# Holding five attention jobs back behind the experts, and normalising the second layer's tokens in three parts

## The chip, the cores and the metric

The kernel runs on one core of a Trainium2 chip, in one launch. The metric is the device time of that launch in microseconds (us). The core has five engines with a program each: TensorE (PE, with its weight loads shown apart as PEld), VectorE (DVE), ScalarE (ACT), GpSimd (POOL) and SyncE (SP), which here only issues transfers. They wait for each other through semaphores.

## The reference

Two layers over 16 sequences of 256 tokens of 128 numbers, all in float32. Layer 0 adds two branches that both read the normalised tokens; layer 1 reads the normalised sum.

```python
xn = _layernorm(x)
x = x + _L0_attn_ref(xn, Wq, Wk, Wv) + _L0_ffn_ref(xn, ...)
#   _L0_attn_ref: 16 heads of 8, softmax attention
#   _L0_ffn_ref:  h = x + attention(layer_norm(x)) (16 heads of 8, with biases and w_o),
#                 then h + moe_ff(layer_norm(h)): 8 experts 128 -> 512 -> 128, top 2
xn = _layernorm(x)
x = x + _L1_attn_ref(xn, P_q, P_k, P_v, P_o) + _L1_ffn_ref(xn, gate_w, w1, w2)
#   _L1_attn_ref: 16 heads of 64; the diagonal of a causal softmax weighs the values
#   _L1_ffn_ref:  16 experts 128 -> 256 -> 128, top 2, a capacity of 640 tokens each
```

## The kernel before

The 4096 tokens lie as 32 tiles of 128 tokens (`NT` = 32) in `X`; `XN` and `YN` hold normalised tokens, `HB` the inner sum of the feed-forward branch.

**The 16-head jobs.** Both 16-head attentions of layer 0 run as one row of 32 jobs (`JOBS`), one job per sequence: 0 to 15 for the feed-forward branch, 16 to 31 for the attention branch (`attention(1)`). A job has 8 units. In unit u of job n, PE computes the transposed scores of job n (L1421), the plain scores of job n+2 (L1401), whose row maxima DVE takes (`reduce`, L871), and the values of unit u-1 (L1436) from the exponentials that ACT makes (L588). Beside the units a job prepares job n+3: PE turns its tokens and projects them (L1380, L1385), ACT keeps the result in `qk`, POOL splits it in a high and a low part (`split`, L444 and L446), and SP copies these over in three transfers (`send_rows`, L267). PE may not start the plain scores of a job whose rows have not landed.

**Experts of layer 0.** When the routing of job 16 to 20's time is known, POOL scatters the 32 tiles of `YN` twice (64 indirect transfers, L424) to `xg`, in order of the expert slots. Before the change it issues eight of them ahead of each of the splits 24 to 31. After job 28 (`JOBS - 3` is 29) PE, ACT, DVE and SP go through 40 steps of 256 slots: SP loads the step's tokens and weights (L293, L296, L299) and stores its result to `yg` (L306); the step's bias is added from `b2all` (L981), which is loaded at the start of the kernel.

**Held jobs and gathers.** Jobs 29, 30 and 31 run after the experts. Meanwhile POOL gathers the experts' results back, again 64 indirect transfers (L433) through eight buffers `got`, and DVE adds each into `X` (`combine`, L1008), with the statistics of a tile after its second one (L776). In the held jobs DVE adds four of them in every second unit, and waits for each in its program's order; the rest follow job 31. SP loads the four weights of layer 1's attention (`praw`, `kraw`, `oraw`, `Pv`) once 12, 28 and 44 of the additions are done (L348, L349); ACT scales and rounds them (L690 to L693), POOL makes the low parts after its last gather (L501, L503), DVE those of `Pv` (L1322, L1324); PE turns `oraw` (L1667).

**Into layer 1.** `layer_norm` waits for all 32 tiles' statistics and normalises them on DVE (L782 to L807). Then `route(1)`: for each of eight groups of four tiles PE transposes (L1631), ACT copies (L681), PE multiplies with the gate (L1643) and DVE keeps the logits (L1038). The first transposes of layer 1's attention (L1679) follow.

The engines' programs are written out by hand; nothing is reordered by a scheduler.

## Time and profile before

| | us |
|---|---|
| median of 3 runs | 1324.62 (1323.48 to 1337.08) |
| the profiled execution | 1316.63 |
| its span | 1314.9 |
| PE busy in the span | 1171.5 (89%) |
| DVE, ACT, POOL busy | 865.5, 776.6, 542.5 |
| experts of layer 0, first transpose to last bias sum | 520.3 to 679.8 |
| held jobs on PE | 679.9 to 735 |
| last gather | 761.4 |
| layer 1's first transpose | 792.7 |

A page of the profile gives each engine's busy time and the span in 40 slices; the views behind it list single instructions in order of time, with the idle time ahead of each and who ended it in brackets. The granted clock of PE is a share of 2.4 GHz: 1.00 is 2.4 GHz, 0.50 is 1.2 GHz.

### The profile page before, as it was taken

The page shows a single profiled execution, that of the slowest core. Times are in us where ns is not written, and L with a number is a line of the kernel's source. Part 1 is how long each engine was busy: PE and PEld are TensorE (multiplying, and loading weights), DVE is VectorE, ACT ScalarE, POOL GpSimd, SP SyncE. Part 2 cuts the span into 40 slices and gives each one's busy share as a digit, 9 for nine tenths or more (in the row PEclk, how much of TensorE's full clock was granted, in tenths as well). Part 3 has the DMA queues.
Part 4 walks back from the last instruction along what each step waited for, and adds up shares of the span by engine and source line. Part 5 has one row for each costly group of instructions (what it writes and reads, how often), then busy time and mean ns, then how long its engine had stood idle before and what let it go on. Part 6 is the DMA issues. An engine that isn't in the chain of part 4 may idle for free.

```text
span 1314.9 us, 26374 instructions
## 1 busy us (share of the span) xinstructions
PE 1171.5 (89%) x9525; PEld 851.7 (65%) x9525; DVE 865.5 (66%) x1355; ACT 776.6 (59%) x1856; POOL 542.5 (41%) x558
## 2 busy tenths in 40 slices
PE   3899999999899999999979357699999899999998
PEld 2555555557455555989864156478888677778886
DVE  6877777775786786222226456886777433599997
ACT  3777667666465676434445314478777522577885
POOL 6123231152115764000017721347888400388884
PEclk9699999988686999999995656899999999999999
DMA  6133331110012233677743300000001365111110
GB/s 171 58 115 114 129 145 61 50 50 26 26 50 83 91 107 122 187 202 201 201 128 86 85 12 1 1 1 23 33 32 34 90 167 168 45 27 45 44 46 27
DMA packets 129095, 107.95 MB, mean 82 GB/s; under 512 B 19248, under 2 KB 112992, under 8 KB 128992
## 3 DMA queue, kind: packets, MB, share of 16 engines
q1 hardware_dynamic: 116912, 79.02, 20.5%
q0 software_dynamic: 11072, 27.28, 6.4%
q8 instruction: 66, 1.08, 0.3%
q10 hardware_dynamic: 1008, 0.26, 0.1%
q14 instruction: 37, 0.30, 0.1%
HBM read 49.38 MB, written 31.46 MB: 61 GB/s over the span
## 4 chain that ended last, share of the span: by engine, by line
PE 50%; DVE 23%; issue 9%; SPq 7%; POOL 5%; DMA 3%; ACT 3%; DVEq 0%; POOLq 0%; ACTq 0%
PE ps L1436 8%; PE ps L1421 5%; PE ps L1401 4%; DVE negm L871 4%; PE ps L1692 3%; PE ps L1782 3%; POOL got L433 3%; PE ps L1380 3%; PE ps L1769 3%; DVE num L1237 3%; PE ps L1748 3%; DVE nm L1231 2%; PE ps L1717 2%; DVE X L1273 2%; SPq L302 2%
## 5 line engine op out<-in xcount | busy, mean ns | idle before, releaser
L871 DVE TENSOR_REDUCE negm<-ps 128x4 f32<-128x1024 f32 x256 | 311.2, 1222 | 107.8 <-PE ps L1401 105.1
L588 ACT ACTIVATE probs<-ps 128x1024 f32<-128x1024 f32 x256 | 261.0, 1025 | 144.5 <-PE ps L1421 143.5
L433 POOL DMA_INDIRECT got<-yg,slot_from x128 | 122.2, 955 | 204.0 <-DMA yg<-ey 169.4
L1436 PE MATMUL ps<-probs,va 128*32 128x256 f32 x2048 | 181.4, 429 | 4.7 <-ACT probs L588 1.0
L1421 PEld LDWEIGHTS ps<-rows 32*128 32x128 f32 x1024 | 84.5, 203 | 127.5 <-issue 101.8
L724 ACT ACTIVATE EX<-ps,nm 128x256 f32<-128x256 f32 x256 | 118.0, 474 | 65.7 <-DVE nm L1231 64.5
L511 POOL TENSOR_TENSOR DG<-EX,ident 128x512 f32<-128x512 f32 x64 | 82.2, 1284 | 173.3 <-ACT EX L719 155.7
L1421 PE MATMUL ps<-rows 32*128 32x256 f32 x1024 | 140.8, 356 | 7.0 <-DVE negm L871 5.9
L1401 PE MATMUL ps<-rows 31*128 31x256 f32 x1024 | 120.3, 315 | 13.0 <-DVE negm L871 6.7
L444 POOL CAST nat<-qk 128x512 fp32r<-128x512 f32 x32 | 19.5, 611 | 262.3 <-ACT qk L566 137.3
L599 ACT ACTIVATE eg<-ps,b1T 128x256 f32<-128x256 f32 x160 | 62.8, 475 | 88.0 <-PE ps L1584 88.0
L1401 PEld LDWEIGHTS ps<-rows 31*128 31x128 f32 x1024 | 87.6, 206 | 27.1 <-DVE negm L871 8.8
L719 ACT ACTIVATE EX<-ps,nm 128x128 f32<-128x128 f32 x256 | 91.3, 383 | 15.6 <-DVE nm L1226 15.4
L513 POOL TENSOR_TENSOR DG<-EX,ident 128x512 f32<-128x512 f32 x64 | 83.6, 1307 | 40.6 <-ACT EX L724 40.0
L1231 DVE TENSOR_REDUCE nm<-ps 128x4 f32<-128x1024 f32 x64 | 78.1, 1220 | 18.9 <-PE ps L1720 18.4
L1717 PE MATMUL ps<-U 64*128 64x256 f32 x512 | 75.3, 414 | 10.4 <-ACT EX L724 10.3
L1595 PE MATMUL ps<-ew,eg 128*128 128x128 f32 x640 | 80.1, 278 | 2.5 <-DMA ew<-in_L_ffn_w_dram 2.1
L1436 PEld LDWEIGHTS ps<-probs,va 128*32 128x32 f32 x2048 | 42.9, 113 | 56.4 <-issue 38.5
L1595 PEld LDWEIGHTS ps<-ew,eg 128*128 128x128 f32 x640 | 74.6, 192 | 6.8 <-issue 4.8
L1237 DVE TENSOR_REDUCE num<-DG 128x8 f32<-128x1024 f32 x64 | 77.3, 1208 | 0.3
L1584 PE MATMUL ps<-exT,ew 128*128 128x256 f32 x320 | 75.8, 380 | 1.5 <-DVE exT L973 1.5
L424 POOL DMA_INDIRECT xg<-YN,slot_to x64 | 62.4, 975 | 20.0 <-issue 18.2
(255 smaller groups left out, 2423.8 us busy)
## 6 DMA issues: line engine op xcount, KB each, us to landing
rows<-nat SPq DMA_DIRECT2D x96, 256.0 KB, 3.0
ew<-in_L_ffn_w_dram SPq DMA_DIRECT2D x80, 256.0 KB, 2.9
xg<-zeros POOLq DMA_DIRECT2D x20, 512.0 KB, 3.3
ex<-xg SPq DMA_DIRECT2D x40, 128.0 KB, 2.2
yg<-ey SPq DMA_DIRECT2D x40, 128.0 KB, 2.1
ex<-xg SPq DMA_DIRECT2D x16, 320.0 KB, 3.5
yg<-ey SPq DMA_DIRECT2D x16, 320.0 KB, 2.8
ew<-in_L_ffn_w_dram SPq DMA_DIRECT2D x32, 128.0 KB, 3.1
```

What stands on the lines that cost most here:

```text
L433: pool.indirect_dma_start(out=got[n % 8][:, :], out_offset=None, in_=yg[l], in_offset=bass.IndirectOffsetOnAxis(ap=slot_from[:, k, t:t + 1 ...
L588: act.activation(probs[:, u % 2, :, :], turned_at(n, u).rearrange("p b (g q) -> p (b g) q", g=2), ACT.Exp, scale=SCALE).then_inc(s["exp_do ...
L719: last = act.activation(EX0[gp][:, i, :], early_at(i), ACT.Exp, bias=nm[gp][:, 0, i:i + 1], accum_out=den[p][:, 0, 4 * g + i:4 * g + i + 1])
L724: last = act.activation(EX1[gp][:, i, :], late_at(i), ACT.Exp, bias=nm[gp][:, 1, i:i + 1], accum_out=den[p][:, 1, 4 * g + i:4 * g + i + 1])
L871: dve.tensor_reduce(negm[n % 2][:, sq, :].rearrange("p (d r) -> p d r", d=2)[:, :, at:at + 2], plain_at(n, u).rearrange("p b (g k) -> p b ...
L1231: dve.tensor_reduce(nm[n % 2][:, 1, :].rearrange("p (c r) -> p r c", r=2), ps[:, 4:6, :].rearrange("p r (c k) -> p r c k", c=2), AX.X, ALU ...
L1237: dve.tensor_reduce(num[n // 4 % 2][:, :, 4 * g:4 * g + 4], DG[n % 2][:, :, :, :], AX.X, ALU.add).then_inc(s["diag_summed"], 1)
L1401: last = pe.matmul(dst[:, di, dg * S:(dg + 1) * S], rows[j][r, 2 * c + dg, 0, sq * P:(sq + 1) * P], rows[j][r, 2 * c + dg, 1, :], start=Tr ...
L1421: last = pe.matmul(dst[:, di, dg * S:(dg + 1) * S], rows[j][r, 2 * c + dg, 1, kt * P:(kt + 1) * P], rows[j][r, 2 * c + dg, 0, :], start=Tr ...
L1436: last = pe.matmul(pv_at[32 * x:32 * x + 32, c * S:(c + 1) * S], va[j][:, kt].rearrange("p a b e -> p (a b e)")[:, at:at + 32], probs[:, u ...
L1595: last = pe.matmul(ps[:, 6 + p, k * D:(k + 1) * D], ex[p]["g"][:, f, k * P:(k + 1) * P], ex[p]["w2"][:, f, :], start=(f == 0), stop=(f == ...
L1717: pe.matmul(late_at(2 * c + r), u[h, c, P:2 * P], u[h, 2 + c, :], start=(c == 0), stop=False)
```

## The change

It moves work, and computes nothing else.

- **Five jobs are held** (`HELD` = 5, `READY` = 26): jobs 27 to 31 follow the experts, not 29 to 31.
- **Scatters**: 14 ahead of split 24, then 10 ahead of each of the splits 25 to 29, not 8 ahead of each up to 31. Splits 30 and 31 now lie between the gathers, after number 6 and number 17.
- **Weights of layer 1's attention** are loaded to `YN` (free once it is scattered) right behind the first two expert steps' loads, with `b2all`, which leaves the loads at the start; POOL scales, rounds and splits them (seven instructions of 128x1024) during the experts. PE turns `oraw` between the experts and job 27, and ACT copies it there. DVE's and ACT's parts of this go.
- **The additions of the gathers** are spread over the held jobs by `added_by`: 13 in ten units from unit 3 on, 48 up to job 31's end, 16 behind it. `got` and the experts' `eg` move into `HB`.
- **Normalising in three parts**: tiles 0 to 15 in the held jobs (statistics in unit 28, then ACT normalises two tiles in each unit from 31 on), 16 to 23 and 24 to 31 in `route(1)`, where DVE's additions lie between the copies of the logits (`between`). `layer_norm` goes.

```diff
+    HELD = 5
+    READY = JOBS - HELD - 1
-        b2all = sb("b2all", [P, E0, D])
-        got = [sb(f"got{k}", [P, D]) for k in range(8)]
+        got = [HB[:, 20 + k, :] for k in range(8)]
+        b2all = YN[:, 24:32, :]
...
+        def added_by(v):
+
+            return min(max(13 * (v - 2) // 10, 0), TOP * NT)
+
+        A_END, B_END = NT // 2, NT - 8
+        ROOT_AT = next(v for v in range(UNITS * HELD) if added_by(v) >= TOP * A_END) + 1
...
-            for n in range(JOBS - 3):
+            for n in range(READY + 1):
                 job(n)
...
                 load_down(e, i)
+
+            sp.dma_start(b2all, A["L0_ffn_b2"].rearrange("(a e) d -> a e d", a=1).broadcast_to([P, E0, D])).then_inc(s["b2_loaded"], 16)
+            for dst, n in ((praw, "L1_attn_P_q"), (kraw, "L1_attn_P_k"), (oraw, "L1_attn_P_o")):
+                sp.dma_start(dst, A[n].rearrange("h d k -> d h k")).then_inc(s["p_loaded"], 16)
+            sp.dma_start(Pv[:, :].rearrange("d (h v) -> d h v", h=HEADS), A["L1_attn_P_v"].rearrange("h d v -> d h v")).then_inc(s["p_loaded"], 16)
...
+            first_split = JOBS // 2 + 8
+            for n in range(first_split, READY + 4):
+                share_of = 14 if n == first_split else -(-(TOP * NT - 14) // (READY + 3 - first_split))
+                for m in range(scattered, min(scattered + share_of, TOP * NT)):
                     scatter(0, YN, m)
...
             for p in range(2):
                 pool.wait_ge(e_stored[p], 16 * (STEPS0 // 2))
-            for n in range(TOP * NT):
-                gather(0, n)
+            left = READY + 4
+            for m in range(TOP * NT):
+                gather(0, m)
+                if left < JOBS and m == 6 + 11 * (left - READY - 4):
+                    split(left)
+                    left += 1
...
+            def root_x(r, a, b):
+                act.wait_ge(s["spread_ready"], r + 1)
+                act.activation(two[:, 2, a:b], two[:, 0, a:b], ACT.Sqrt).then_inc(s["root_ready"], 1)
+
+            def norm_x(t, shifts):
+
+                act.wait_ge(s["shift_ready"], shifts - 2)
+                act.activation(XN[:, t, :], X[:, t, :], ACT.Identity, scale=two[:, 4, t:t + 1], bias=two[:, 6, t:t + 1]).then_inc(s["xn_ready"], 1)
...
+                        v = UNITS * (n - READY - 1) + u
+                        if v == ROOT_AT:
+                            root_x(4, 0, A_END)
+                        if v > ROOT_AT + 2:
+                            for t in range(2 * (v - ROOT_AT - 3), min(2 * (v - ROOT_AT - 2), A_END)):
+                                norm_x(t, 5)
...
+                        v = UNITS * (n - READY - 1) + u
+                        if v >= 0:
+                            for m in range(added_by(v - 1), added_by(v)):
+                                combine(m)
+                        if v == ROOT_AT:
+                            spread_x(0, A_END)
+                        if v == ROOT_AT + 2:
+                            shift_x(4, 0, A_END)
...
+            def between(n):
+
+                end = TOP * NT
+                if n == 0:
+                    for m in range(added_by(UNITS * HELD - 1), TOP * B_END):
+                        combine(m)
+                    spread_x(A_END, B_END)
+                    for m in range(TOP * B_END, TOP * B_END + 2):
+                        combine(m)
+                    shift_x(5, A_END, B_END)
+                elif n < 4:
+                    for m in range(TOP * B_END + 3 * n - 1, TOP * B_END + 3 * n + 2):
+                        combine(m)
+                elif n == 4:
+                    for m in range(TOP * B_END + 11, end):
+                        combine(m)
+                    spread_x(B_END, NT)
...
+                    for t in range(B_END, NT):
+                        dve.tensor_scalar(XN[:, t, :], X[:, t, :], st[:, 0, t:t + 1], two[:, 4, t:t + 1], ALU.subtract, ALU.mult).then_inc(s["xn_ready"], 1)
```

POOL's program before, from split 30 on: the last eight scatters, split 31, the gathers in one row, and the two low parts behind them (`x64` is a count, the `xg` and `yg` are the slot tables in HBM).

```order
L444 CAST nat<-qk 128x2x256
L446 TENSOR_TENSOR nat<-qk,nat 128x2x256
L424 DMA xg<-YN,slot_to 10240x128 x8
L444 CAST nat<-qk 128x2x256
L446 TENSOR_TENSOR nat<-qk,nat 128x2x256
L433 DMA got<-yg,slot_from 128x128 x64
L501 TENSOR_TENSOR PkL<-kraw,PkH 128x1024
L503 TENSOR_TENSOR PqL<-praw,PqH 128x1024
```

The same place in the changed kernel, from its last ten scatters on (its lines are one to three further down; `got` is now called `HB`, `kraw` and `praw` are `YN`).

```order
L425 DMA xg<-YN,slot_to 10240x128 x10
L445 CAST nat<-qk 128x2x256
L447 TENSOR_TENSOR nat<-qk,nat 128x2x256
L501 TENSOR_SCALAR YN<-YN 128x1024
L502 CAST PkH<-YN 128x1024
L503 CAST PvH<-Pv 128x1024
L505 CAST PqH<-YN 128x1024
L508 TENSOR_TENSOR PkL<-YN,PkH 128x1024
L508 TENSOR_TENSOR PvL<-Pv,PvH 128x1024
L508 TENSOR_TENSOR PqL<-YN,PqH 128x1024
L434 DMA HB<-yg,slot_from 128x128 x7
L445 CAST nat<-qk 128x2x256
```

The weights moved from behind the gathers to ahead of them, and two splits from ahead of the experts into the gathers. On SP the loads stand behind those of the second expert step, and ahead of the third step's.

```order
L304 DMA ew21<-in_L0_ffn_w2_dram 128x4x128
L319 DMA YN<-in_L0_ffn_b2_dram 128x1024
L321 DMA YN<-in_L1_attn_P_q_dram 128x16x64
L321 DMA YN<-in_L1_attn_P_k_dram 128x16x64
L321 DMA YN<-in_L1_attn_P_o_dram 128x16x64
L322 DMA Pv<-in_L1_attn_P_v_dram 128x16x64
```

On DVE, unit 4 of job 28 in the changed kernel: `negm` are the row maxima of job 30, between them the additions of the gathers.

```order
L896 TENSOR_REDUCE negm0<-ps 128x2x2
L907 RECIPROCAL rec<-ps 128x32
L909 TENSOR_TENSOR o<-ps,rec 128x256
L1037 SCALAR_TENSOR_TENSOR X<-HB,tw,X 128x128
L807 BN_STATS stats<-X 128x6
L1037 SCALAR_TENSOR_TENSOR X<-HB,tw,X 128x128
L896 TENSOR_REDUCE negm0<-ps 128x2x2
```

In job 28 there was no addition before; now ten or eleven lie in each of the jobs 28 to 31.

## Rows read from the trace of the kernel before

**Rows 1.** Windows: stretch, length, busy time per engine with instructions, granted clock, DMA share, GB/s
```profile
477.00:490.70 13.70, 13.05 (x144) 7.61 (x144) 10.67 (x13) 9.46 (x13) 9.48 (x10) 1.00 0.30 99
...
527.00:677.00 150.00, 147.68 (x1001) 133.99 (x999) 36.78 (x77) 61.97 (x156) 0.00 (x0) 1.00 0.71 196
...
680.00:702.00 22.00, 15.64 (x130) 8.47 (x130) 15.56 (x29) 8.59 (x10) 14.89 (x16) 0.67 0.19 51
702.00:717.00 15.00, 14.41 (x98) 5.96 (x98) 7.09 (x22) 8.41 (x10) 11.34 (x13) 0.50 0.35 90
...
772.40:792.70 20.30, 19.98 (x97) 19.88 (x97) 7.81 (x33) 6.06 (x9) 0.00 (x0) 0.50 0.00 1
```

**Rows 2.** Timeline of POOL: start, length, engine, line, operation, idle before it and releaser
```profile
455.93 0.61 POOL L444 CAST nat<-qk 128x512 fp32r<-128x512 f32 x1 [1.61 <-ACT qk L566]
...
458.05 1.00 POOL L424 DMA_INDIRECT xg<-YN,slot_to  x1 [0.16 <-issue]
...
466.95 0.96 POOL L424 DMA_INDIRECT xg<-YN,slot_to  x1 [0.30 <-issue]
469.68 0.61 POOL L444 CAST nat<-qk 128x512 fp32r<-128x512 f32 x1 [1.77 <-ACT qk L566]
```

**Rows 3.** Timeline of SP, transfers issued around the experts' start
```profile
471.67 3.43 SPq L267 DMA_DIRECT2D rows<-nat  x3
...
499.51 1.92 SPq L267 DMA_DIRECT2D rows<-nat  x3
...
516.52 0.39 SPq L293 DMA_DIRECT2D ex<-xg  x1
...
523.45 0.38 SPq L293 DMA_DIRECT2D ex<-xg  x1
```

**Rows 4.** Timeline of PE, jobs and the experts' third transpose
```profile
478.02 0.50 PE L1401 MATMUL ps<-rows 31*128 31x256 f32 x4 [0.48 <-DMA rows<-nat]
...
526.17 0.38 PE L1575 MATMUL ps<-ident,ex 128*128 128x128 f32 x2
```

**Rows 5.** DMA view, issues of two weights: KB each, us from issue to landing
```profile
oraw<-in_L_attn_P_o_dram SPq DMA_DIRECT2D x1, 512.0 KB, 4.5
Pv<-in_L_attn_P_v_dram SPq DMA_DIRECT2D x1, 512.0 KB, 6.8
```

**Rows 6.** Timeline of DVE from the experts' last step
```profile
679.42 0.42 DVE L981 TENSOR_TENSOR ey<-ps,b2all 128x256 f32<-128x256 f32 x1 [3.14 <-PE ps L1595]
```

**Rows 7.** Timeline of POOL, first and last of 64 gathers, and the low part
```profile
682.54 1.01 POOL L433 DMA_INDIRECT got<-yg,slot_from  x1 [169.39 <-DMA yg<-ey]
...
761.45 0.95 POOL L433 DMA_INDIRECT got<-yg,slot_from  x1 [0.30 <-issue]
762.41 2.36 POOL L501 TENSOR_TENSOR PkL<-kraw,PkH 128x1024 fp32r<-128x1024 f32 x1
```

**Rows 8.** Timeline of DVE, additions of gathers and a tile's statistics
```profile
748.73 0.81 DVE L1008 SCALAR_TENSOR_TENSOR X<-got,tw,X 128x128 f32<-128x128 f32 x2
...
749.78 0.79 DVE L1008 SCALAR_TENSOR_TENSOR X<-got,tw,X 128x128 f32<-128x128 f32 x2
...
762.71 4.96 DVE L1008 SCALAR_TENSOR_TENSOR X<-got,tw,X 128x128 f32<-128x128 f32 x2 [0.50 <-DMA got<-yg,slot_from]
```

**Rows 9.** Timeline of PE, projections one job apart at the lower clock
```profile
389.15 2.07 PE L1380 MATMUL ps<-xT,wqkv 128*128 128x256 f32 x4
...
411.69 2.07 PE L1380 MATMUL ps<-xT,wqkv 128*128 128x256 f32 x4
```

**Rows 10.** Timeline of PE, held jobs and layer 1's first transpose
```profile
690.80 0.79 PE L1421 MATMUL ps<-rows 32*128 32x256 f32 x4 [5.58 <-DVE negm L871]
...
710.11 1.11 PE L1445 MATMUL ps<-ident,ctxT 128*128 128x128 f32 x4
...
725.19 1.11 PE L1445 MATMUL ps<-ident,ctxT 128*128 128x128 f32 x4
...
792.67 0.69 PE L1679 MATMUL ps<-ident,XN 128*128 128x128 f32 x2 [0.32 <-DVE LG L1038]
```

More of the change, by code:

```diff
@@ L153, in build @@
             wqk_raw = sb("wqk_raw", [P, 2, D], F32, early)
-        with ExitStack() as early:
-            praw = sb("praw", [P, HEADS, DK], F32, early)
-            kraw = sb("kraw", [P, HEADS, DK], F32, early)
-            oraw = sb("oraw", [P, HEADS, DV], F32, early)
+        praw, kraw, oraw = (YN[:, 8 * i:8 * i + 8, :].rearrange("p a (b k) -> p (a b) k", k=DK) for i in range(3))
         with ExitStack() as routing:
@@ L659, in attention @@
                     act.activation(tmp[:, 1, :], tmp[:, 0, :], ACT.Exp).then_inc(s["odds_ready"], 1)
-                for n in range(n0 + pas + 1, n0 + JOBS // 2 - 3):
+                middle = READY + 1 if pas else n0 + JOBS // 2 + 1
+                for n in range(n0 + pas + 1, middle):
                     job(n)
                 if pas:
-                    copy_c(n0 + JOBS // 2 - 4)
+                    copy_c(READY)
                     experts()
-                for n in range(n0 + JOBS // 2 - 3, n0 + JOBS // 2 + 1 - pas):
-                    job(n, bool(pas) and n == n0 + JOBS // 2 - 3)
+                    act.wait_ge(s["po_turned"], 1)
+                    act.activation(PoT[:, :, :], ps_m.rearrange("p b (c d) -> p (b c) d", d=D), ACT.Copy).then_inc(s["po_copied"], 1)
+                for n in range(middle, n0 + JOBS // 2 + 1 - pas):
+                    job(n, n == middle)
                 copy_c(n0 + JOBS // 2 - pas)
@@ L673, in route @@
                         root(3, NT - 8, NT)
+                    if l == 1 and n == 4:
+                        for t in range(A_END, B_END):
+                            norm_x(t, 6)
+                    if l == 1 and n == 6:
+                        root_x(6, B_END, NT)
                     act.wait_ge(s["rt_turned"], NT // 4 * l + n + 1)
@@ L686, in _ @@
             attention(1)
[L689 to L697 removed]
+            for t in range(2 * (UNITS * HELD - ROOT_AT - 3), A_END):
+                norm_x(t, 5)
+            root_x(5, A_END, B_END)
             route(1)
@@ L788, in moments, with spread_x, shift_x @@
                 then(dve.scalar_tensor_tensor(out=var, in0=var, scalar=1.0 / D, in1=dif, op0=ALU.mult, op1=ALU.add))
[L790 to L792 removed]
+            def spread_x(a, b):
+                dve.wait_ge(s["stats_taken"], 2 * NT + b)
                 moments(a, b)
[L795 to L808 removed]
+                dve.tensor_scalar(two[:, 0, a:b], st[:, 2, a:b], EPS, None, ALU.add).then_inc(s["spread_ready"], 1)
+            def shift_x(r, a, b):
+                dve.wait_ge(s["root_ready"], r + 1)
+                then(dve.reciprocal(two[:, 4, a:b], two[:, 2, a:b]))
+                dve.scalar_tensor_tensor(out=two[:, 6, a:b], in0=st[:, 0, a:b], scalar=-1.0, in1=two[:, 4, a:b], op0=ALU.mult, op1=ALU.mult).then_inc(s["shift_ready"], 1)
             def both_norms(r, a, b):
@@ L844, in _ @@
             dve.wait_ge(s["rows_init"], 12)
+            tiles_added = [0]
             def attention(pas):
@@ L951, in attention @@
                 chain = ranking(0) if pas else iter(())
-                for n in range(n0 + pas, n0 + JOBS // 2 - 3):
+                middle = READY + 1 if pas else n0 + JOBS // 2 + 1
+                for n in range(n0 + pas, middle):
                     if pas and n < n0 + 5:
@@ L960, in attention @@
                     experts()
-                for n in range(n0 + JOBS // 2 - 3, n0 + JOBS // 2 + 1 - pas):
+                for n in range(middle, n0 + JOBS // 2 + 1 - pas):
                     job(n)
@@ L1205, in _ @@
             attention(1)
-            for h in range(12, NT // 2):
-                combine(0, h // 2, h % 2)
-            layer_norm(4, X, XN, "xn_ready", 2 * NT, 3 * NT)
-            dve.wait_ge(s["p_low"], 2)
             route(1)
@@ L1464, in beside @@
                     of = pas if not known else (n + 3) // (JOBS // 2)
+                    if u == 0 and n == READY + 1:
+                        pe.wait_ge(s["po_copied"], 1)
                     if u == 0 and more >= 1:
@@ L1662, in _ @@
             pe.wait_ge(s["x_added"], B)
-            pe.wait_ge(s["p_loaded"], 64)
-            for c in range(HEADS // 2):
-                last = pe.transpose(ps[:, 6 + c // 4, (c % 4) * D:(c % 4 + 1) * D], oraw[:, 2 * c:2 * c + 2, :].rearrange("p a k -> p (a k)"), ident[:, :])
-            last.then_inc(s["po_turned"], 1)
-            pe.wait_ge(s["po_copied"], 1)
             route(1)
```

136 lines of the change are left out of this document (54 added, 82 removed).

## The prediction

> **What bounds the kernel now.** I read the stages in the windows first [rows 1]. In a job at the full clock PE is busy 13.05 of 13.70 us, in the experts 147.68 of 150: PE sets the pace of both. Behind the experts it doesn't. From 680 to 702 PE works 15.64 of 22 us, and its granted clock falls to 0.50, that is 1.2 GHz. Then the timelines, engine by engine. The experts' last result is there at 679.84 [rows 6]; POOL starts its 64 gathers at 682.54 and the last one at 761.45 [rows 7], one each (761.45 - 682.54) / 63 = 1.25 us. DVE adds the last of them at 767.67 [rows 8], and layer 1's first transpose comes at 792.67 [rows 10]. So from 735 to 762 everything waits for gathers, and then 25 us for a normalisation and a routing that nothing overlaps. What follows 792.67 is not touched. I therefore cost three spans: up to the experts' start, the experts, and from their end to the first transpose of layer 1, which is 792.67 - 679.84 = 112.8 us before.
>
> **1. Up to the experts: -23.9 us.** Two jobs leave. Splits are 469.68 - 455.93 = 13.75 us apart [rows 2], jobs 13.7 [rows 1], so two take -27.4. But POOL now has ten scatters per job. They start (466.95 - 458.05) / 7 = 1.27 us apart [rows 2]; eight and a split leave a gap of 1.77 us ahead of the next split. Two more cost 2.54, less 1.61 to 1.77 that were free, and a small issue gap stays: the period of POOL is 14.85, and each split falls 1.1 us further behind. The first is 0.7 late (14 scatters fit into the longer job 21), the fifth, split 29, 4.8. Rows have no slack: PE's scores of 478.02 waited 0.48 us for them [rows 4], 8.3 after their split's start at 469.68, with a slow issue of 3.43 us; with the usual 1.92 [rows 3] it is 6.8, so some 0.9 us are free. Split 28 is 4.1 late, so job 26 begins 3.2 to 4.1 late; I take 3.5. SP then sends split 29's rows and issues the first expert load 1.4 later, as at 516.52; that fits the same moment. Sum -23.9; -27.4 and -21 as ends.
>
> **2. The experts: +12.8 us.** The five new transfers move 0.5 MB of bias and 2 MB of weights, and SP issues them ahead of the third step's tokens, which before were issued at 523.45 [rows 3] and turned at 526.17 [rows 4]. Their price: `oraw` and `Pv`, issued 0.4 us apart, landed 4.5 and 6.8 us after issue [rows 5]. The second is 2.7 later than the first for 0.5 MB, so four take about 10.8; the bias, in longer pieces, 1.5. The first loads are through by about 522.7 (the tokens issued at 523.45 met no queue, and were turned 2.7 us later), the new ones at 522.7 + 12.3 = 535; the tokens land at 536.5, and PE, which has done its first steps, sits idle for 10.3 us. The ends: 0 if the third step's small transfer is served beside the weights, 14 if SP is held up too. As for the clock: an idle 5.58 us ended with PE at 0.50 [rows 1, 10], so I take it to be low when the experts resume. PE is busy without gaps there; for 5 us at half speed I put 2.5. Sum +12.8.
>
> By the Trainium skill (DMA: Bandwidth & Descriptors, Queues, rings and completion order) all transfers of SP share one row of rings, and descriptors are consumed in ring order on each engine. By that the third step's tokens cannot pass the weights, and the whole 10.3 stands; without it the stall could be near 0. The 6.8 beside 4.5 fits the rule, but no row here shows a small transfer behind a large queue.
>
> POOL's seven instructions are hidden under the experts: the two that move were 2.36 us each [rows 7], all seven at most 17 us, and POOL has nothing in 150 us there [rows 1]. Moving them also ends a collision: DVE's last two additions took 4.96 us where other pairs take 0.8 [rows 8], exactly while L501 and L503 behind it ran. That is 4.2 us back, within span 3.
>
> **3. From the experts' end to layer 1's first transpose: 122.1 us, +9.3.** Count from 679.84, as t = 0.
> - PE turns `oraw` and waits for ACT's copy: +1.5. Job 27 has six additions; a pair with its statistics takes 749.78 - 748.73 = 1.05 us [rows 8]. DVE's 10.67 of a job [rows 1] becomes 13.8, just at the pace of PE. Job 27 ends at about 16.3.
> - Job 28 needs split 30. It stands behind seven gathers: 2.7 + 7 x 1.25 = 11.5, and rows are usable 6.8 to 8 later, at 19.1. PE idles about 2.8 us. Queued behind it: all of job 28, and DVE's maxima.
> - Jobs 28 and 29 add 10 and 11 gathers: 10.67 + 5.3 = 16 us of DVE, more than PE's 13.05. If PE keeps 2.4 GHz they run at DVE's pace, 16.7 and 15.8. At 1.2 GHz a job with projections takes 411.69 - 389.15 = 22.5 [rows 9], one without about 19. I take the low clock from the stall on: it stayed from 690.80 to past 725.19 in the last such phase, though PE was busy 14.41 of 15 us [rows 1, 10]. Job 28 takes 22.5, job 29 17.5 (the clock back in part): 59.1. Split 31 (behind gather 17, at 27.5) is in time.
> - Jobs 30 and 31: four units of 1.3; in unit 28 ACT waits for DVE's seven small instructions and loads two tables, 3.5; then twelve units of (725.19 - 710.11) / 8 = 1.88 [rows 10], which covers ACT's two normalisations in each. PE's jobs end at 59.1 + 5.2 + 3.5 + 22.5 = 90.3, I take 90.2.
> - Only 48 additions are in; gathers are held eight ahead of them, so eight gathers still have to start. Turning the last context takes 3.3. DVE then adds three at a time between copies of logits that PE makes every 2.5 us at 1.2 GHz, so it also waits for PE. Two additions, then three for each of three groups, five at the end: the last is done 19.3 after the jobs, at 109.5. Gathers alone would end at 2.7 + 80 + two splits of 2.1 (455.93 to 458.05 [rows 2]) + 2.6 = 89.5; so they no longer bound it.
> - After the last addition: statistics and moments 1.6, root and reciprocal 0.7, four tiles 1.2, then two groups of transposes at 1.1 and four of logits at 1.7 at the low clock: 12.6, where it was 25.0. That is 122.1.
>
> **Sum.** -23.9 + 12.8 + 9.3 = -1.8. The profiled execution took 1316.63 us (span 1314.9 and 1.7 around it), so 1314.8; the median of the runs is 8.0 above that execution, at 1324.62, so on the metric 1322.8, say 1323.
>
> One more rule. By the Trainium skill (SBUF — State Buffer, Who interferes with whom) a DVE instruction with two SBUF inputs and a POOL instruction that reads SBUF block each other for their whole length. The 4.96 us agrees. By it the splits 30 and 31, which now run among additions, can each hold DVE for up to 2 us; that would be +4 at most in jobs that DVE paces, and the sum -1.8 becomes at most +2.
>
> **The rivals.**
> - *The clock stays at 2.4 GHz in the held jobs.* For it: the jobs at 477 ran at 1.00 with PE busy 95% [rows 1]. Against it: the stall at job 28, and DVE's pace, which leaves PE idle a sixth. Then jobs end at 83.1, 7 us sooner: 1316.
> - *The weights' transfers stay hidden, or nearly.* Each step needs 0.6 MB and DMA is busy 0.71 [rows 1]; if the third step's tokens pass the queue, 8 to 12.8 us come back. With the low clock behind: 1310 to 1315; with the first rival's clock too: 1303.
> - *Slower: PE stays at 1.2 GHz in the experts after the stall.* One mechanism at one place: the experts' third step. Each us at half speed costs half a us, since PE is busy 98% there. The last low phase was over 34 us long [rows 10]; that would cost 17 where I count 2.5, so 1337, and it decides from about 33 us on. Against it: the experts leave PE no gap, the held jobs did.
> - *The change doesn't reach the path*: the gathers as before set the end. Then the third span is 89.5 + 12.6 = 102 and the time 1303. Against it, PE's jobs are later than the gathers in my sum, by 20 us.
>
> **How the numbers follow.** Low clock and full stall, 1323, has 0.45, with its own range 1316 to 1330. Clock at 2.4 GHz with the stall, 1316: 0.17. Weights hidden (with either clock) or gathers as the bound, 1303 to 1315: 0.26, most of it under 1311. Slower, 1330 to 1340: 0.12. What a measurement of this kernel can tell from no change is about 1%, 1311 to 1338. That gives 0.25 faster, 0.65 same, 0.10 slower. The range leaves out the outer parts of both sides: 1304 to 1335.
>
> **What would show it.** Right or wrong step by step: the first transpose of the experts near 496; a pause of PE of about 10 us between the experts' second and third step, ended by the tokens' transfer; the experts about 172 us long; PE waiting for rows at job 28; a granted clock of 0.50 in jobs 28 and 30; the held jobs ending some 90 us after the experts, the last gather's addition 19 after that, and 12 to 13 us from there to the first transpose of layer 1. I am wrong if the pause isn't there, if the held jobs stay at the full clock, or if layer 1's own 522 us change.

## The result, and the profile after

The changed kernel took 1336.69 us (median of 20 runs, 1326.13 to 1361.14), the kernel before beside it 1326.17: a ratio of 1.0092, 95% interval 1.0063 to 1.0121, so about 12 us slower (the two medians are 10.5 apart). I had said 1323 and a range of 1304 to 1335. The range misses by 1.7 us, the sign is wrong. Medians below are over all runs of a kernel, the ratios leave disturbed runs out, and the one profile of the run e3 below is of a disturbed run.

The profiled execution took 1327.27 us (before: 1316.63), 10.6 more, with a span of 1325.5. The page of the changed kernel, busy times, then the granted clock in 40 slices:

```profile
PE 1197.9 (90%) x9525; PEld 866.5 (65%) x9525; DVE 854.8 (64%) x1353; ACT 784.1 (59%) x1881; POOL 551.2 (42%) x563
PEclk9589999998798698999986556899999999999999
```

PE computes the same 9525 matmuls and is busy 26.4 us longer. That is the clock, so I look where it is low. First the part ahead of the experts. Timeline of POOL in the changed kernel: the first and the last of the 14 scatters, split 24, and later the splits 26 and 27.

```profile
399.25 1.12 POOL L425 DMA_INDIRECT xg<-YN,slot_to  x1 [1.09 <-DVE tmp L1228]
...
415.86 0.96 POOL L425 DMA_INDIRECT xg<-YN,slot_to  x1 [0.30 <-issue]
416.82 0.62 POOL L445 CAST nat<-qk 128x512 fp32r<-128x512 f32 x1
...
454.69 0.61 POOL L445 CAST nat<-qk 128x512 fp32r<-128x512 f32 x1 [7.97 <-ACT qk L589]
...
469.29 0.62 POOL L445 CAST nat<-qk 128x512 fp32r<-128x512 f32 x1
```

Before, each split waited 1.6 us or more for ACT's `qk` [rows 2]. Split 24 and split 27 here have no wait: their data had long been there, POOL was late. Between the two, at split 26, POOL waits 7.97 us. Timeline of PE, and windows (columns as in [rows 1]) around it:

```profile
423.30 0.79 PE L1446 MATMUL ps<-rows 31*128 31x256 f32 x4 [4.46 <-DMA rows<-nat]
...
523.32 0.69 PE L1623 MATMUL ps<-ident,ex 128*128 128x128 f32 x2 [11.21 <-DMA ex<-xg]
```
```profile
419.00:455.00 36.00, 31.70 (x198) 17.12 (x198) 16.20 (x18) 14.61 (x19) 21.54 (x23) 0.53 0.25 82
455.00:500.00 45.00, 44.05 (x472) 25.33 (x472) 35.73 (x43) 31.83 (x38) 35.94 (x38) 1.00 0.29 99
...
516.00:524.00 8.00, 0.69 (x3) 0.69 (x4) 0.00 (x0) 0.00 (x0) 1.07 (x1) 0.52 1.16 225
524.00:677.00 153.00, 150.59 (x1019) 137.30 (x1017) 37.24 (x77) 59.55 (x152) 11.72 (x7) 0.99 0.68 192
```

PE stops 4.46 us for the rows of a job, and its clock stays at 0.50 to 455, though it is then busy all the time. That was in no term of my sum. The experts' third step waits 11.21 us for its tokens, and the clock is back at 527; 524 to 677 is as fast as [rows 1]. SP's timeline shows who stood in the queue:

```profile
507.31 0.50 SPq L319 DMA_DIRECT2D YN<-in_L_ffn_b_dram  x1
507.86 0.43 SPq L321 DMA_DIRECT2D YN<-in_L_attn_P_q_dram  x1
508.32 5.04 SPq L321 DMA_DIRECT2D YN<-in_L_attn_P_k_dram  x1
513.41 1.91 SPq L321 DMA_DIRECT2D YN<-in_L_attn_P_o_dram  x1
515.36 2.34 SPq L322 DMA_DIRECT2D Pv<-in_L_attn_P_v_dram  x1
518.30 1.79 SPq L298 DMA_DIRECT2D ex<-xg  x1
```

The third step's tokens, issued at 523.45 with 0.38 us before [rows 3], could only be issued at 518.30 here, 12.5 us behind the first transpose of 505.83: the four weights held SP itself for 9.8 us, from 507.86 to 517.70.

Windows of the part behind the experts' end, up to the last context transpose of job 31 and from there to layer 1's first transpose; then that transpose, in PE's timeline:

```profile
677.77:772.70 94.93, 88.60 (x633) 44.38 (x633) 57.63 (x124) 57.28 (x75) 56.82 (x60) 0.58 0.20 57
772.70:802.40 29.70, 21.47 (x100) 20.75 (x101) 14.67 (x61) 10.47 (x20) 8.34 (x9) 0.50 0.08 22
```
```profile
802.40 0.69 PE L1720 MATMUL ps<-ident,XN 128*128 128x128 f32 x2 [0.32 <-DVE LG L1092]
```

PE, which before worked 67.7 of 112.7 us there, is now busy 110 of 124.6, at a mean granted clock of 0.58 and 0.50, so nearly all of it at 1.2 GHz. Some 16 us of the first window, up to 684 and from 710 to 721, are the exception. The gathers in one row no longer set the end [rows 7]: PE's jobs do, and behind them the chain of logits and additions, for which the last gathers wait (the last one starts at 786.67, once DVE has made a buffer free). In spans:

| | start to experts | experts | to layer 1 | rest |
|---|---|---|---|---|
| before | 520.3 | 159.5 | 112.8 | 522.2 |
| after | 505.8 | 171.9 | 124.7 | 523.1 |
| difference | -14.5 | +12.4 | +11.9 | +0.9 |
| predicted | -23.9 | +12.8 | +9.3 | 0 |

### The profile page after: what moved, and what is told of

Its sections match the earlier page's. It is cut to its first block, busy times and chain, and to the rows that moved or that the text cites. A ratio compares the mean times of both kernels' runs of the same rounds, so it can differ in the third digit from the quotient of the medians.

```text
span 1325.5 us, 26414 instructions
## 1 busy us (share of the span) xinstructions
PE 1197.9 (90%) x9525; PEld 866.5 (65%) x9525; DVE 854.8 (64%) x1353; ACT 784.1 (59%) x1881; POOL 551.2 (42%) x563
## 4 chain that ended last, share of the span: by engine, by line
PE 49%; DVE 23%; issue 9%; SPq 9%; POOL 5%; ACT 3%; DMA 1%; DVEq 0%; POOLq 0%; ACTq 0%
PE ps L1481 8%; PE ps L1466 6%; DVE negm L896 5%; PE ps L1446 4%; POOL xg L425 3%; PE ps L1733 3%; PE ps L1823 3%; DVE num L1285 3%; PE ps L1810 3%; PE ps L1425 3%; PE ps L1789 2%; SPq L307 2%; DVE nm L1279 2%; PE ps L1758 2%; DVE X L1321 2%
## 5 line engine op out<-in xcount | busy, mean ns | idle before, releaser
L434 POOL DMA_INDIRECT HB<-yg,slot_from x128 | 122.9, 960 | 201.9 <-DMA yg<-ey 144.6
L1481 PE MATMUL ps<-probs,va 128*32 128x256 f32 x2048 | 190.2, 448 | 5.4 <-ACT probs L611 2.1
L1466 PEld LDWEIGHTS ps<-rows 32*128 32x128 f32 x1024 | 88.2, 212 | 128.8 <-issue 107.1
L1466 PE MATMUL ps<-rows 32*128 32x256 f32 x1024 | 146.3, 368 | 1.2 <-DVE negm L896 0.7
L1446 PE MATMUL ps<-rows 31*128 31x256 f32 x1024 | 123.6, 323 | 17.4 <-DVE negm L896 6.7
L622 ACT ACTIVATE HB<-ps,b1T 128x256 f32<-128x256 f32 x160 | 62.7, 474 | 101.1 <-PE ps L1632 101.0
L1446 PEld LDWEIGHTS ps<-rows 31*128 31x128 f32 x1024 | 91.9, 216 | 30.6 <-ACT probs L611 9.2
L1279 DVE TENSOR_REDUCE nm<-ps 128x4 f32<-128x1024 f32 x64 | 78.1, 1221 | 18.9 <-PE ps L1761 18.4
L1758 PE MATMUL ps<-U 64*128 64x256 f32 x512 | 75.6, 416 | 10.4 <-ACT EX L755 10.3
L1643 PE MATMUL ps<-ew,HB 128*128 128x128 f32 x640 | 81.1, 281 | 2.4 <-DMA ew<-in_L_ffn_w_dram 1.7
L1643 PEld LDWEIGHTS ps<-ew,HB 128*128 128x128 f32 x640 | 76.0, 195 | 6.0 <-issue 4.9
```

The costliest lines, as they stand in the source:

```text
L434: pool.indirect_dma_start(out=got[n % 8][:, :], out_offset=None, in_=yg[l], in_offset=bass.IndirectOffsetOnAxis(ap=slot_from[:, k, t:t + 1 ...
L1279: dve.tensor_reduce(nm[n % 2][:, 1, :].rearrange("p (c r) -> p r c", r=2), ps[:, 4:6, :].rearrange("p r (c k) -> p r c k", c=2), AX.X, ALU ...
L1446: last = pe.matmul(dst[:, di, dg * S:(dg + 1) * S], rows[j][r, 2 * c + dg, 0, sq * P:(sq + 1) * P], rows[j][r, 2 * c + dg, 1, :], start=Tr ...
L1466: last = pe.matmul(dst[:, di, dg * S:(dg + 1) * S], rows[j][r, 2 * c + dg, 1, kt * P:(kt + 1) * P], rows[j][r, 2 * c + dg, 0, :], start=Tr ...
L1481: last = pe.matmul(pv_at[32 * x:32 * x + 32, c * S:(c + 1) * S], va[j][:, kt].rearrange("p a b e -> p (a b e)")[:, at:at + 32], probs[:, u ...
L1643: last = pe.matmul(ps[:, 6 + p, k * D:(k + 1) * D], ex[p]["g"][:, f, k * P:(k + 1) * P], ex[p]["w2"][:, f, :], start=(f == 0), stop=(f == ...
```

## The experiments

One row per kernel. "24 to 29" is the time between POOL's casts of split 24 and split 29, five jobs ahead of the experts. The spans are those of one profile each; the experts' span runs from their first transpose to the last addition of the bias.

| run | held, scatters per split, weights | median (runs) | ratio, 95% | 24 to 29 | experts | to layer 1 |
|---|---|---|---|---|---|---|
| before | 3, 8, behind | 1324.9 to 1325.7 | 1 | 69.4 | 159.5 | 112.8 |
| after | 5, 14 then 10, in a row | 1336.69 (20) | 1.0092, 1.0063 to 1.0121 | 81.6 | 171.9 | 124.7 |
| e8 | the same again | 1336.09 (6) | 1.0064, 1.0010 to 1.0118 | 83.4 | 171.4 | 124.4 |
| e1 | 5, 14 then 10, spread | 1340.89 (6) | 1.0146, 1.0081 to 1.0211 | 83.4 | 162.1 | 124.7 |
| e11 | the same as e1 | 1329.44 (12) | 1.0046, 1.0007 to 1.0085 | 81.6 | 160.8 | 124.8 |
| e2 | 5, 8 then 10 and 6 behind, in a row | 1335.74 (12) | 1.0084, 1.0029 to 1.0138 | 81.7 | 171.9 | 124.7 |
| e5 | 5, as e2, spread | 1342.30 (6) | 1.0109, 1.0050 to 1.0168 | 91.3 | 165.0 | 124.5 |
| e10 | 5, 9 (ten left out), spread | 1313.05 (6) | 0.9862, 0.9808 to 0.9916 | 68.8 | 160.9 | 124.6 |
| e6 | 5, 8 (16 left out), spread | 1310.73 (6) | 0.9867, 0.9813 to 0.9921 | 68.7 | 161.4 | 124.4 |
| e3 | 4, 10 then 9, spread | 1313.31 (12) | 0.9909, 0.9862 to 0.9956 | 69.5 | 161.4 | 112.0 |
| e4 | 3, 8, spread | 1312.47 (12) | 0.9919, 0.9880 to 0.9958 | 68.9 | 161.3 | 97.0 |
| e9 | 3, 14 then 8, spread | 1313.33 (12) | 0.9905, 0.9865 to 0.9946 | 79.9 | 160.9 | 96.9 |
| e7 | 3, 8, in a row | 1322.02 (6) | 0.9959, 0.9903 to 1.0015 | 68.9 | 171.0 | 96.5 |

**e1 and e11: the weights' loads spread.**

```diff
-            for dst, n in ((praw, "L1_attn_P_q"), ...):
-                sp.dma_start(dst, ...).then_inc(s["p_loaded"], 16)
-            sp.dma_start(Pv..., A["L1_attn_P_v"]...).then_inc(s["p_loaded"], 16)
-            with sp.Fori(0, STEPS0 // 2 - 2) as h:
-                for p in (1, 0):
-                    next_loads(2 * h + 2 - p, p)
+            at = (0, 3, 5, 7, 9, STEPS0 // 2 - 2)
+            for k in range(5):
+                with sp.Fori(at[k], at[k + 1]) as h:
+                    for p in (1, 0):
+                        next_loads(2 * h + 2 - p, p)
+                if k < 4:
+                    sp.dma_start(weights[k][0], weights[k][1]).then_inc(s["p_loaded"], 16)
```

> The changed kernel with one edit: the four weights of layer 1's attention are not loaded behind the second expert step, but one at a time, behind the expert pairs 3, 5, 7 and 9 of the experts' loop; the bias stays where it is. My theory: the pause of 11.21 us ahead of the experts' third gate-up step is the queue of these four transfers. Then it shrinks to about 1.5 us (the bias), nothing comes back later, since each 0.5 MB now meets two steps that leave the DMA engines idle 0.29 of 7.5 us, and PE's clock doesn't fall there: the experts take 160 to 162 us instead of 172, the kernel 11 to 13 us less than the changed one, about 1315 in the profiled execution. Rival: the weights cost the same wherever they are loaded (4 times 2.7 us, as pauses of PE ended by an expert's weights), and the time stays within 3 us of the changed kernel's.

The experts took 162.1 us, 9.8 less than in the changed kernel. But the six runs had a median of 1340.89, above the changed kernel. (The 159.5 us that the next expectation names leave out the last step, whose bias is added at 702.29.) In that profile the experts began at 540.57: the clock had been low from 254 to 365, 374 to 389, 398 to 431 and again behind the stop for rows. The span and the whole disagree, so the same kernel ran again.

> The changed kernel with the four weights spread over the expert pairs, once more: its six runs had a median of 1340.89, above the changed kernel's 1336.69, though in the profile the experts took 159.5 us instead of 171.9. My theory: the 12.4 us of the experts are real, and what eats them is the clock ahead of the experts, which has fallen once more or longer for it (low from 452 to 488 and again at 509); by pure chance of executions the median would now come to 1324 to 1330. Rival: the spread loads cost the time systematically, for a reason ahead of the experts or in the held jobs: 1336 to 1345 again.

Twelve runs: 1329.44, with 160.8 us of experts. Over all 18 runs the median is 1331.4, 5 us below the changed kernel's, not the 10 to 11 that the experts gained. Its window over the experts:

```profile
519.50:679.90 160.40, 153.15 (x1040) 139.72 (x1040) 38.29 (x80) 63.97 (x161) 12.81 (x7) 1.00 0.75 210
```

**e2: a smaller first share.** 14 becomes 8, and the six that are left follow split 29.

```diff
-                share_of = 14 if n == first_split else -(-(TOP * NT - 14) // (READY + 3 - first_split))
+                share_of = 8 if n == first_split else 10
...
+            for m in range(scattered, TOP * NT):
+                scatter(0, YN, m)
```

> The changed kernel with one edit: eight scatters ahead of split 24, not 14; ten ahead of each of the splits 25 to 29 as before, and the last six behind split 29. My theory: the 14 in one row make split 24 late by 6 us, PE stops 4.46 us for the rows of job 24 and goes on at 1.2 GHz for 30 us; this, which my sum did not have, is most of the 9.4 us that the experts start later than I said. Then PE has no stall over 1 us at job 22 and no low clock follows it, and the experts' first transpose comes at 497 to 500 instead of 505.8 (POOL alone needs 94 us from 399), the kernel 6 to 9 us less than the changed one. Rival: the clock falls in this part anyway, as it did in the kernel before at 387 to 415 without any such stall; then the six scatters behind split 29 make the start as late as in the changed kernel, and the time is the same within 3 us.

The stop of 4.46 us is gone, and the time is the same: 1335.74. In this profile PE waits 1.01 us for rows at 465.26, and its clock is low from 465 to 497. The edit also has a price of its own: the six scatters behind split 29 hold the experts' first tokens, and PE stops for these (PE's timeline):

```profile
465.26 0.50 PE L1447 MATMUL ps<-rows 31*128 31x256 f32 x4 [1.01 <-DMA rows<-nat]
...
510.03 0.66 PE L1624 MATMUL ps<-ident,ex 128*128 128x128 f32 x2 [4.91 <-DMA ex<-xg]
```

So my theory that the lump of 14 is most of the loss fell, and the rival, which had both of these, held. How much the lump costs by itself this run can't say; e9 is for that.

**e8: the changed kernel again.**

> The changed kernel once more, for a second profile and times beside the others. My theory: the experts take 172 us, and the stretch from their end to layer 1's first transpose 125 us, as in the first profile; what differs between its executions is the part up to the experts (506 in the first profile), by periods of the low clock, each worth 10 to 15 us. A stop of PE of about 4.5 us for the rows of a job near 423 is there again, and the clock falls behind it. Rival: that stop was particular to one execution; then the experts start near 497.

The stop at 423 did not come back: here the clock had been low from 395 to 425 already, the job was longer, and the 14 scatters fitted. Yet the experts began at 515.63, not at 497. Timeline of PE, windows, and the pause in the experts:

```profile
461.42 0.60 PE L1446 MATMUL ps<-rows 31*128 31x256 f32 x4 [1.77 <-DMA rows<-nat]
...
532.10 0.69 PE L1623 MATMUL ps<-ident,ex 128*128 128x128 f32 x2 [10.42 <-DMA ex<-xg]
```
```profile
425.00:461.00 36.00, 34.31 (x372) 19.47 (x372) 29.53 (x36) 25.76 (x30) 28.65 (x30) 1.00 0.33 111
461.00:494.00 33.00, 32.58 (x212) 17.94 (x213) 15.46 (x17) 14.51 (x19) 18.11 (x20) 0.53 0.17 57
494.00:515.00 21.00, 20.42 (x229) 11.22 (x228) 17.90 (x23) 14.28 (x18) 12.30 (x13) 1.00 0.37 118
```

A wait of 1.77 us for rows, and then 33 us at half speed. I read it so that the wait comes wherever POOL's lateness has used up the slack, and that the lump only decides how early. So the suspect is the pace, ten scatters a job.

**e5, e6, e10: POOL's pace.** e5 has both edits of e1 and e2. e6 and e10 have `share_of = 8` and `share_of = 9`, leave the rest of the scatters out and wait for so many fewer; the experts then work on tokens of which the last eight or five tiles are missing, in as many steps.

> The changed kernel, five jobs held, with both edits of before: eight scatters ahead of split 24 and six behind split 29, and the four weights loaded one at a time behind the expert pairs 3, 5, 7 and 9. My theory: POOL, with ten scatters and a split per job (14.6 us), still cannot keep up with 13.7 us jobs, so PE stops for rows somewhere ahead of the experts and its clock falls for some 30 us; the experts themselves take 160 us: 1320 to 1326 in the median, 10 to 14 less than the changed kernel. Rival: early stalls are gone with the lump of 14, the experts start at 497, and the time is 1310 or less. A second rival: spreading the weights brings nothing, as the six runs of the first such kernel (1340.89) seem to say: 1335 or more.

> The changed kernel, five jobs held, weights spread, with the last 16 scatters left out: eight ahead of each of the splits 24 to 29, so the last eight tiles are never scattered. This takes away POOL's excess in the jobs ahead of the experts, and nothing else. My theory: then no job waits for its rows, the clock stays high from job 24 to the experts, and these start at 492 to 497 behind the same early part (two jobs of 13.7 us less than before): about 1302 to 1308, some 15 us less than with all 64 scatters and both edits. Rival: the clock falls ahead of the experts anyway, or the scatters cost nothing there: within 4 us of the run with all of them.

> Five jobs held, weights spread, nine scatters ahead of each of the splits 24 to 29 and the last ten left out (the last five tiles are never scattered). The run with eight (16 left out) took 1310.73, that with all 64 as 8, 10 and 6 took 1342.3. My theory: the threshold is where POOL's period passes the job's 13.7 us. Nine scatters at 1.27 and a split of 2.1 are 13.5 us, so it just keeps pace: 1310 to 1316, the stretch from split 24's job to the experts within 2 us of that with eight. Rival, a cost per scatter without a threshold: half way, 1322 to 1330.

e5: 1342.30, slower than I expected: its second rival, that spreading the weights brings nothing, held. PE waited 2.24 us for rows at 461.64, with 57 us of low clock behind it, and, as in e2, for the experts' first tokens (4.71 us at 529.31, then a granted clock of 0.50 from 530 to 540), which is in the 165.0 us of its experts' stretch. Its window, and for comparison those of e6 and e10 from the same place to the experts:

```profile
461.00:518.00 57.00, 56.36 (x362) 30.94 (x363) 27.34 (x31) 24.67 (x31) 31.16 (x33) 0.52 0.18 61
```
```profile
403.50:501.30 97.80, 94.30 (x1006) 53.20 (x1006) 80.56 (x105) 69.10 (x84) 60.01 (x62) 1.00 0.29 96
```
```profile
420.00:502.60 82.60, 80.13 (x860) 45.25 (x852) 65.76 (x78) 59.08 (x72) 58.14 (x61) 1.00 0.31 103
```

With eight or nine scatters the granted clock is 1.00 all the way. With nine, POOL still waits for ACT at each split, just (timeline of POOL, e10):

```profile
438.33 0.61 POOL L448 CAST nat<-qk 128x512 fp32r<-128x512 f32 x1 [0.38 <-ACT qk L592]
452.00 0.61 POOL L448 CAST nat<-qk 128x512 fp32r<-128x512 f32 x1 [0.35 <-ACT qk L592]
465.67 0.61 POOL L448 CAST nat<-qk 128x512 fp32r<-128x512 f32 x1 [0.36 <-ACT qk L592]
```

0.35 us of slack per job where eight left 1.6 to 1.8 [rows 2]; a tenth scatter takes 1.27. Eight and nine cost the same within 3 us, ten costs 16 to 29 us more than nine (1329.44 to 1342.30 against 1313.05). That is a threshold, as the theory said, and no price per scatter. e5's 29 us have the wait for the first tokens in them; the cleaner pair is e10 and e11. The number of scatters in all isn't the cause: e3, below, makes all 64, at nine per split behind a first ten, and its clock stays high from 432 to the experts.

**e3, e4: four jobs held, three jobs held.**

```diff
-    HELD = 5
+    HELD = 4
...
-                share_of = 14 if n == first_split else -(-(TOP * NT - 14) // (READY + 3 - first_split))
+                share_of = 10 if n == first_split else -(-(TOP * NT - 10) // (READY + 3 - first_split))
```

e4 has `HELD = 3`, eight per split, and `2 * (v - 2)` in `added_by`; both have e1's edit.

> The changed kernel with four jobs held (28 to 31), ten scatters ahead of split 24 and nine ahead of each of the splits 25 to 30, and the weights' loads spread as in the run before. Nine scatters and a split take 13.5 us, just a job. My theory: PE stays fed up to the experts, so their first transpose comes at about 507, one job later than two jobs less; the held part has one job less at 1.2 GHz (17.5 us) while gathers now end near 86 behind the experts, which still is not later than the jobs (about 73) by more than what the additions allow: layer 1's first transpose some 115 us behind the experts' end. Sum against the profiled execution of before: -13, +1, +2: about 1307. Rival, that holding jobs costs nothing by itself: the same time as with five held and spread weights, 1315.

> The changed kernel with three jobs held as before the change (29 to 31), eight scatters ahead of each of the splits 24 to 31, the weights' loads spread, and two additions in every held unit (32 by unit 18). What is left of the change is the early weights and the normalisation in three parts. My theory: the experts start at 520 as before, take 160 us, and gathers set the end of the held part: last gather near 81 behind the experts, then 12.6 for statistics, normalisation and routing where it was 25.0: layer 1's first transpose 98 to 101 us behind the experts instead of 112.8, the kernel 12 us less than before: 1303 to 1306, ratio 0.991. Rival: PE needs its rows of jobs at 1.2 GHz after the additions, so that the routing's transposes are late by themselves: no more than 5 us less than before.

Both are faster than the kernel before, by less than 1%: 0.9909 and 0.9919. e3 came out at 1313.31 where I had expected 1307, so its rival, 1315, was nearer; e4's ratio is the expected one, though its profiled execution, 1312.68, was 7 us or more above the 1303 to 1306 that I had named, as it began the experts at 529.91. In e4, gathers run to the end (timelines of POOL and PE), and what follows them is short:

```profile
773.24 0.95 POOL L437 DMA_INDIRECT HB<-yg,slot_from  x1 [0.31 <-issue]
```
```profile
779.42 1.11 PE L1682 MATMUL ps<-ident,XN 128*128 128x128 f32 x4 [10.91 <-DVE XN L1075]
...
788.24 0.69 PE L1723 MATMUL ps<-ident,XN 128*128 128x128 f32 x2 [0.32 <-DVE LG L1095]
```

From the end of the last gather, 774.2, to the transpose at 788.24 it is 14.0 us, where it was 792.67 - 762.4 = 30.3 [rows 7, 10]. These 16.3 us are two gains. From the last addition (before 767.67, in e4 776.22) to the transpose it is 12.0 us instead of 25.0: that is the normalisation in parts. The last addition itself stands 3.0 us behind the start of the last gather instead of 6.2, since POOL's low parts, beside which two additions took 4.96 us [rows 8], are gone from there: that is the weights' move. The third span falls from 112.8 to 97.0. And the series 97.0, 112.0, 124.7 for three, four and five held jobs prices a held job at 15.0 and 12.7 us, about what it saves ahead of the experts (13.7).

**e9: the lump in a kernel that keeps pace.** `share_of = 14 if n == first_split else 8`, otherwise e4.

> Three jobs held and the weights spread, as in the run of 1312.47 us, with one edit: 14 scatters ahead of split 24, eight ahead of each further one, and the last two ahead of split 31. It puts the change's lump of 14 into a kernel whose POOL otherwise keeps pace. My theory: PE stops 3 to 5 us for the rows of a job (the split is late by 6 scatters, 7.6 us, less what slack there is), its clock falls for 30 us behind it, which costs another 12 to 15, and the small slack of 1.5 us per job on POOL doesn't make it up: 10 to 20 us more, 1322 to 1332. Rival: the lump is worth its own stop, no more than 5 us, or nothing: up to 1318.

The profile has my stop and my low clock to the microsecond (PE's timeline, and a window):

```profile
423.32 0.79 PE L1449 MATMUL ps<-rows 31*128 31x256 f32 x4 [4.44 <-DMA rows<-nat]
```
```profile
419.00:455.00 36.00, 31.68 (x198) 17.09 (x198) 16.24 (x18) 14.65 (x19) 17.71 (x19) 0.53 0.22 75
```

And yet the median is 1313.33 against 1312.47 of e4: I was wrong again about the lump. In e9's profile the clock was high for much of 326 to 395, where e4's was low:

```profile
326.00:395.00 69.00, 60.80 (x508) 37.53 (x509) 51.42 (x104) 36.13 (x45) 5.65 (x6) 0.81 0.11 36
```
```profile
326.00:395.00 69.00, 66.25 (x408) 41.22 (x408) 41.32 (x90) 29.49 (x38) 4.64 (x6) 0.53 0.07 24
```

The experts began at 533.3 and 529.9. The first row is e9's, the second e4's. I read it so: behind a job that the low clock has made long the lump finds room, behind a short one it doesn't, and the sum is nearly the same. Of the five profiles with the lump the four in which the clock was high beside it (after, e1, e9, e11) have a stop of 4.4 to 4.5 us, and e8, where it had been low, has none; that it evens out in the median is argued from this and not shown apart. The two profiles alone would have charged the lump with 79.9 - 68.9 = 11 us in five jobs.

**e7: the weights in a row, three jobs held.** e4 without e1's edit.

> Three jobs held, eight scatters per split and two additions per held unit, as in the run of 1312.47 us, but with the four weights at the change's own place, behind the second expert step's loads. It doses the weights' queue in a kernel whose early part is that of before. My theory: PE stops 10 to 12 us ahead of the experts' third gate-up step (8 us for the weights and the rest for the bias) and the experts take 172 us instead of 161: 10 to 13 us more than with spread weights, 1322 to 1326. Rival: the weights cost nothing in the end, since a pause of PE is followed by steps that run faster: within 4 us of 1312.

1322.02, 9.5 us more than e4, a little under what I expected. The pause is 7.74 us here (PE's timeline), the experts' stretch is 9.7 us longer than e4's, and the next one as long (96.5 and 97.0):

```profile
545.71 0.69 PE L1623 MATMUL ps<-ident,ex 128*128 128x128 f32 x2 [7.74 <-DMA ex<-xg]
```

## Why the prediction was wrong

**What makes the 12 us.** From the medians: the early weights and the parts of the normalisation, with three jobs held and the loads spread, bring 1325.2 to 1312.5 (e4). The weights in a row add 9.5 (e7), and 9.7 in the experts' span; the medians alone would not carry this, as the intervals of the two ratios overlap. Five jobs instead of three add nothing by themselves (e6 and e10, 1310.7 and 1313.1), but the pace of ten scatters that goes with them adds 16.4 (e11 against e10), or 18.4 with the 18 runs of e1 and e11. 1312.5 + 9.5 + 16.4 is 1338.4, with 18.4 it is 1340.4; measured 1336.7. The parts are no clean sum: at ten scatters per split the kernels with spread weights (1329.4, 1340.9, 1342.3) are as a group no faster than those with the weights in a row (1335.7, 1336.1, 1336.7), though their experts' stretches are 6 to 11 us shorter. Their profiles reach the experts later (519.5 to 540.6 against 505.8 to 515.6). For e5 a part of it is named above; for the rest I have no cause beyond the spread between executions of the clock ahead of the experts, and that stays open.

**Step 1, up to the experts, -23.9, is the step that failed**: in the profiles it is -14.5 and, in e8, -4.7. (One profile's start of the experts is not worth more than some 10 us: e4, at before's pace with three jobs held, began them at 529.91, 9.6 later than before.) The count was right where nothing stopped: five jobs' worth of splits took 68.7 to 69.5 us in all kernels at eight or nine per split. The term for POOL's ten scatters per job, from which I took job 26 to begin 3.5 us late, had POOL's pace right too: 469.29 - 454.69 = 14.6 where I had 14.85. (The steps to the 3.5 don't agree with each other: at 1.1 us per split, split 28, the fifth, is 5.1 late and not 4.1; 4.1 and 4.8 fit 0.85 per split, which is what was measured. That is 1 us.) What was wrong was to cost late rows as lateness only. "Rows have no slack" stood in my own text, and the rule that a stop of PE brings the low clock stood in the experts' term. I didn't put them together: PE waited 1.0 to 4.5 us for rows, and 32 to 57 us at 1.2 GHz followed, in every one of the six profiles with ten scatters (after, e1, e2, e5, e8, e11). In the five with eight or nine and no lump (e3, e4, e6, e7, e10) there was no such wait (0.44 us at most), and the clock was high from split 25 to the experts. That the pace costs the time is shown by the medians of e10 and e11; that it does so through the low clock is what the profiles show side by side. Splits 24 to 29 took 81.6 to 91.3 us instead of my 74.3. A second, smaller miss: "The first is 0.7 late (14 scatters fit into the longer job 21)" took the length of a job from the profile of the kernel before, where the clock was low just then. In the changed kernel's profile it was not; e9's median, 0.9 us above e4's, speaks for this evening out over executions.

**Step 2, the experts, +12.8, measured +12.4** (and +11.9 in e8). The pause was 11.21 and 10.42 us where I had 10.3, ended by the tokens' transfer, and the clock came back at 527. The size was right, but for the most part by another way. I had the tokens issued in time and waiting in the queue; "SP is held up too" was only my upper end. Before, they were issued 3.2 us behind the experts' first transpose (523.45 and 520.3), now 12.5, so 9.3 us of the delay came from SP being held. The rest is that they were turned 5.0 us after issue instead of 2.7. The weights' own landing times were longer than I took, up to 9.7 us. By the Trainium skill (DMA: Bandwidth & Descriptors, Queues, rings and completion order) descriptors are consumed in ring order on each engine. The trace agrees: `Pv`, issued at 515.36, landed 7.5 us later, and the tokens issued at 518.30 were turned just behind that, at 523.32. Spread over the loop, the same bytes left the experts 1.3 to 2.6 us longer than before (e1, e3, e4, e11), with the bias's queue in it, instead of 12.4.

**Step 3, +9.3, measured +11.9.** The low clock in the held jobs was as forecast, but it fell at 684, in job 27, and was high once more from 710 to 721. The stall of 2.8 us for split 30's rows did not come: at 1.2 GHz job 27 was long enough to hide it. PE's jobs ended 96.1 us behind the experts (I had 93.5 with the last context), the last addition 112.7 (109.5), and 12.0 us later layer 1 began (12.6). The collision of POOL's split and DVE's additions, which I bounded by 4 us, was one addition of 0.92 us instead of 0.35:

```profile
690.28 0.92 DVE L1037 SCALAR_TENSOR_TENSOR X<-HB,tw,X 128x128 f32<-128x128 f32 x1
```

**The rivals.** The clock did not stay high in the held jobs, and the weights were not hidden. The slower rival, 1337 by 34 us of low clock behind a stop, had the right mechanism and the right price, and the wrong place: I looked for it in the experts, where the clock came back, and not a few jobs ahead of them, where I had myself made the rows late. That its 1337 is so near the measured 1336.7 is partly chance. "The change doesn't reach the path" was wrong: the gathers did leave it, and PE at the low clock took it. The 20 us that I set against this rival are misread, though: in my sum PE's jobs end at 90.2 and the gathers at 89.5, and the 20 us are the last addition's, 109.5. Layer 1's own time did not change (523.1 to 522.2).

The -27.4 for two jobs ahead of the experts, which I counted in full, is given back behind them: 124.7 - 97.0 = 27.7 for the same two jobs. I had both numbers in the sum, but credited the third span's gain (the normalisation) to the change as a whole. It would have been there with three held jobs as well.

## What to carry to other kernels

An engine with slack per period, given one more instruction than fits, cost far more than the excess here, where it feeds TensorE: divide the slack [rows 2] by the instruction's length first, and stop at the whole number. Price every stop of PE that a change makes with the low clock that may follow it, wherever the stop is, and ask of a job moved out of one phase what clock the phase that receives it runs at. Bulk transfers that nothing needs soon belong one at a time between a loop's own loads, not in a row ahead of them.

A stop and a low clock in one profile are no proof of what they cost: e9 had both and lost nothing in the median that these runs can tell (0.9905 against 0.9919). Only the medians against a kernel without the cause decide.

## What was unexpected in the hardware

- A wait of 1.77 us (e8), with PE busy 34.31 of the 36 us ahead of it, was followed by 33 us at the lower level, one of 2.24 us (e5) by 57 us, though PE was busy 32.58 and 56.36 us of that. After the pause of 11.21 us ahead of the experts' third step, which ended at 523.32, the clock was high from 527 on. How long the low clock stays is not given by the length of the stop.
- Nor does its length tell whether it comes at all. Ahead of the scatters PE waits for the same row maxima in both kernels: before, for 1.02 us at 385.36, with a granted clock of 0.51 from 387 to 411 behind it; after, for 1.02 us at 391.04, with 1.00 from 392 to 403.
- Executions of one kernel differ in where the clock is low between 250 and 430 us: the routing ahead of `attention(1)` was reached at 337.2 us in e1 and at 321.2 in e11, the same kernel.
- SP was held 5.04 us in issuing one transfer of 512 KB behind others, and 9.8 us by four in a row; spread (e4), one such transfer took it 0.38 us.
